# Edge rows fetched by SyncE and ScalarE: 33 tiles of 13 blocks, shared row by row, with byte offsets

## The edit

SyncE and ScalarE now share two or three whole tiles in a block (three in blocks 0, 2, ..., 12 of a turn), 70 rows of each tile by SyncE and 58 by ScalarE. The row numbers are multiplied by 64 once, in the stage that prepares the edges, and stored in a list of their own, so that a row DMA addresses the table as bytes. A register load takes up to 32 numbers in place of 16. Before the norm is ready, SyncE issues the rows of 6 blocks and ScalarE those of 7; SyncE stays 6 blocks ahead after that. ScalarE issues a block's rows at once, not a quarter before each unit. The bounds of TensorE's loaded step numbers (`min_val`, `max_val`) are dropped.

```diff
-BY_HAND = 2
-LOADED = 16
+HAND = 3
+BY_HAND = [3 if b % 2 == 0 else 2 for b in range(RING)]
+SP_ROWS = 70
+ACT_ROWS = P - SP_ROWS
+LOADED = 32
+AHEAD = 6
+EARLY_ROWS = 7

-def fetch_rows(eng, nc, out, table, numbers, a, z, landed):
-    for n in range(a, z, LOADED):
-        _, nums = nc.values_load_multi_w_load_instructions(numbers[:, n:n + LOADED], engines=[eng.engine])
+def fetch_rows(eng, nc, out, table, numbers, landed):
+    count = numbers.shape[1]
+    for n in range(0, count, LOADED):
+        z = min(n + LOADED, count)
+        _, nums = nc.values_load_multi_w_load_instructions(numbers[:, n:z], engines=[eng.engine])
         for j, v in enumerate(nums):
-            eng.dma_start(out[n + j:n + j + 1, :], table[bass.ds(v, 1), :]).then_inc(landed, 16)
+            eng.dma_start(out[n + j:n + j + 1, :].bitcast(U8),
+                          table[bass.ds(v, FEAT * 4)].rearrange("(a f) -> a f", a=1)).then_inc(landed, 16)

+            act.wait_ge(wide_read, 2 * batches)
+            last = typ8[:, :].rearrange("p (b t) -> p b t", t=SPAN)[:, :, SPAN - HAND:]
+            nc.scalar.activation(hand[:, :, :], last, ACT.Copy, scale=float(FEAT * 4)).then_inc(hand_ready, 1)

 # SyncE
             for b in range(RING):
                 sp.dma_start(idx[:, b, :], env.idx1_d[:, b * SPAN:(b + 1) * SPAN]).then_inc(idx_in[b], 16)
-                load_nums(0, b)
             if norm:
                 norm.sp(sp)
+            for b in range(RING):
+                load_nums(slice(b, b + 1), b)
...
+            for b in range(AHEAD):
+                gather(0, b)
             sp.wait_ge(started, 1)
...
-                    gather(i, b)
+                    gather(i + (b + AHEAD) // RING, (b + AHEAD) % RING)
                     sp.wait_ge(scaled, (i * RING + b + 1) * UNITS)

 # GpSimd
-                    gather(i, b, UNIT - BY_HAND)
+                    gather(i, b, UNIT - BY_HAND[b])

 # ScalarE
+            if norm:
+                norm.act_flags(act)
+            for b in range(EARLY_ROWS):
+                gather(0, b)
+            if norm:
+                norm.act_list(act)
+                act.wait_ge(norm.list_read, norm.batches)
+            for b in range(EARLY_ROWS):
+                for u in range(UNITS):
+                    scale(0, b, u, UNIT)
             with act.Fori(0, TURNS - 1) as i:
                 for b in range(RING):
+                    turn, slot = i + (b + EARLY_ROWS) // RING, (b + EARLY_ROWS) % RING
+                    gather(turn, slot)
                     for u in range(UNITS):
-                        gather(i, b, u)
-                        scale(i, b, u, UNIT)
+                        scale(turn, slot, u, UNIT)

 # TensorE
                     _, where = nc.values_load_multi_w_load_instructions(
-                        env.steps[0:1, bass.ds(m * SPAN + g * GROUP, GROUP)], engines=[pe.engine],
-                        min_val=0, max_val=RTILES * GROUP - 1)
+                        env.steps[0:1, bass.ds(m * SPAN + g * GROUP, GROUP)], engines=[pe.engine])
```

More of the change, by code:

```diff
@@ L7 @@
 U16 = mybir.dt.uint16
+U8 = mybir.dt.uint8
 I16 = mybir.dt.int16
@@ L69 @@
 LAST_UNIT = FULL_TILES + 1 - (TILES - UNIT)
-SP_TILE = SPAN - 1
-ACT_TILE = SPAN - 2
-BY_HAND = 2
-LOADED = 16
+HAND = 3
[5 more added lines that the diff above has]
+EARLY_ROWS = 7
+BLOCKS = TILES // SPAN
 UNITS0 = SPAN0 // UNIT
@@ L78 @@
 assert STEPS - (WINS - 1) <= TILES and ACC_WINS >= WINS - 1 + GROUP and WINS0 == SETS * TPW
+assert 0 < AHEAD < RING and 0 < EARLY_ROWS < RING and BLOCKS == TURNS * RING and max(BY_HAND) <= HAND
 assert ROUNDS * PER_ROUND <= GATES and HOLD + 1 < RING and RING0 >= 3
@@ L188, in stage_edges @@
         got = s.sb("got", [P, 2, SPAN // PARTS, P], I32)
+        hand = x_sb[:, :, :].rearrange("p a b -> p (a b)")[:, 0:BLOCKS * HAND].bitcast(I32).rearrange(
+            "p (b t) -> p b t", t=HAND)
         pad = s.sb("pad", [16, (TILES * P - EDGES) // 16], I32)
@@ L202, in stage_edges @@
             "got_turned"), s.sem("got_used")
-        idx0_ready, idx1_ready, wide_turned, wide_read, idx_out = map(s.sem, (
-            "idx0_ready", "idx1_ready", "wide_turned", "wide_read", "idx_out"))
+        idx0_ready, idx1_ready, wide_turned, wide_read, hand_ready, idx_out = map(s.sem, (
+            "idx0_ready", "idx1_ready", "wide_turned", "wide_read", "hand_ready", "idx_out"))
         stored = [s.sem(f"stored{b}") for b in range(2)]
@@ L252, in _ @@
             sp.dma_start(env.idx1_d, typ8[:, :]).then_inc(idx_out, 16)
-            sp.wait_ge(idx_out, 32)
+            sp.wait_ge(hand_ready, 1)
+            sp.dma_start(env.hand_d, hand[:, :, :].rearrange("p b t -> p (b t)")).then_inc(idx_out, 16)
+            sp.wait_ge(idx_out, 48)
             sp.wait_ge(tables_back, 96)
@@ L899, in pe, with act_flags @@
             last.then_inc(self.list_turned, 1)
-    def act(self, act):
+    def act_flags(self, act):
         for n, starts in enumerate(self.keep_sets):
@@ L907, in act, with act_list @@
             self.nc.scalar.copy(self.keep_turned[:, 0:width], self.keep_turn_ps[:, 0:width]).then_inc(self.keep_read, 1)
+    def act_list(self, act):
         view = self.env.big0[:, :].rearrange("q (p k) -> q k p", k=PER)
@@ L1030, in stage_layer @@
         by_node = lambda d: d.rearrange("(w n) f -> n w f", n=P)
+        hand_d = env.hand_d.rearrange("e (b t) -> b t e", t=HAND)
+        table_bytes = table.rearrange("n f -> (n f)").bitcast(U8)
         block = s.block()
@@ L1034, in _, with load_nums @@
         def _(sp):
[L1035 to L1038, removed]
+            def load_nums(at, b):
+                n = BY_HAND[b]
+                for to, a, z in ((env.sp_nums, 0, SP_ROWS), (env.act_nums, SP_ROWS, P)):
+                    sp.dma_start(to[:, b, 0:n, :].rearrange("a t e -> a (t e)"), hand_d[at, HAND - n:, a:z]
+                                 ).then_inc(nums_in[b], 16)
             def gather(i, b):
@@ L1044, in gather @@
                 sp.sem_inc(sp_claimed, 1)
-                fetch_rows(sp, nc, rows[:, b * SPAN + SP_TILE, :], table, env.sp_nums[:, b, :], 0, P, sp_rows[b])
+                for t in range(BY_HAND[b]):
+                    fetch_rows(sp, nc, rows[0:SP_ROWS, (b + 1) * SPAN - BY_HAND[b] + t, :], table_bytes,
+                               env.sp_nums[:, b, t, :], sp_rows[b])
             for b in range(RING):
                 sp.dma_start(idx[:, b, :], env.idx1_d[:, b * SPAN:(b + 1) * SPAN]).then_inc(idx_in[b], 16)
-                load_nums(0, b)
             if norm:
                 norm.sp(sp)
+            for b in range(RING):
+                load_nums(slice(b, b + 1), b)
             sp.dma_start(bias_in[:, :], bias.rearrange("(a c) -> a c", a=1).to_broadcast([P, FEAT])
                          ).then_inc(root_in, 16)
+            for b in range(AHEAD):
+                gather(0, b)
             sp.wait_ge(started, 1)
@@ L1064, in _ @@
                                  ).then_inc(idx_in[b], 16)
-                    load_nums((i + 1) * RTILES, b)
-            for b in range(RING - 1):
+                    load_nums(bass.ds((i + 1) * RING + b, 1), b)
+            for b in range(AHEAD, RING - 1):
                 gather(TURNS - 1, b)
@@ L1085, in _, with gather @@
                 for b in range(RING):
-                    gather(i, b, UNIT - BY_HAND)
+                    gather(i, b, UNIT - BY_HAND[b])
             for b in range(RING):
-                gather(TURNS - 1, b, UNIT - BY_HAND if b < RING - 1 else LAST_UNIT)
+                gather(TURNS - 1, b, UNIT - BY_HAND[b] if b < RING - 1 else LAST_UNIT)
         @block.scalar
         def _(act):
[L1092 to L1103, removed]
+            def gather(i, b):
+                act.wait_ge(nums_in[b], (i + 1) * 32)
+                act.sem_inc(act_claimed, 1)
+                act.wait_ge(free, i * RING + b + 1)
+                act.sem_inc(act_claimed, 1)
+                for t in range(BY_HAND[b]):
+                    fetch_rows(act, nc, rows[SP_ROWS:P, (b + 1) * SPAN - BY_HAND[b] + t, :], table_bytes,
+                               env.act_nums[:, b, t, :], act_rows[b])
             def scale(i, b, u, count):
-                by_hand = BY_HAND if u == UNITS - 1 and count == UNIT else 0
+                by_hand = BY_HAND[b] if u == UNITS - 1 and count == UNIT else 0
                 if u < UNITS - 1:
@@ L1109, in scale @@
                 else:
-                    act.wait_ge(landed[b][u], i * (16 * (UNIT - BY_HAND)) + 16 * (count - by_hand))
+                    act.wait_ge(landed[b][u], i * (16 * (UNIT - BY_HAND[b])) + 16 * (count - by_hand))
                 if by_hand:
-                    act.wait_ge(sp_rows[b], (i + 1) * (16 * P))
-                    act.wait_ge(act_rows[b], (i + 1) * (16 * P))
+                    act.wait_ge(sp_rows[b], (i + 1) * (16 * SP_ROWS * by_hand))
+                    act.wait_ge(act_rows[b], (i + 1) * (16 * ACT_ROWS * by_hand))
                 for j in range(u * UNIT, u * UNIT + count):
```

(18 more changed lines are left out.)

## What the kernel has to compute

```python
x_src = x[src]
for r in range(NUM_RELATIONS):
    msg = msg + jnp.where((edge_type == r)[:, None], x_src @ W[r], 0)
cnt = jnp.zeros((num_nodes, NUM_RELATIONS)).at[dst, edge_type].add(1.0)
norm = 1.0 / jnp.maximum(cnt[dst, edge_type], 1.0)
agg = jax.ops.segment_sum(msg * norm[:, None], dst, num_segments=num_nodes)
return agg + x @ root + bias
```

## Baseline

| | before |
|---|---|
| median of 3 executions | 18338.87 us (18289.29 to 18340.29) |
| profiled execution, time / span | 18246.83 us / 18245.0 us |
| busy: PE, DVE, ACT, POOL | 7678.6, 3705.8, 2971.1, 13098.1 us |
| granted TensorE clock over the span | 0.516 |
| row DMAs issued by ACT, by SP | 26368, 26368 |
| indirect DMAs of POOL in the two layers | 12870 |
| first indirect DMA of the first relational layer | at 1624.91 us |
| ACT has the norm copied and starts on its rows | at 2169.93 us |
| one unit of ACT in steady state: 32 row DMAs, then 16 scalings | 13.80 us, then 3.28 us |
| one load of 16 row numbers by SP (TENSOR_LOAD, median) | 1233 ns |

### Profiler output for the unedited kernel

One profiled execution on the slowest core, in us unless ns is written; L12 is line 12 of the kernel. 1 busy time (PEld: TensorE's weight loads), 2 busy tenths in 40 slices (PEclk: granted clock), 3 DMA queues, 4 the chain that ended last, 5 costly groups with the idle time before them and its releaser, 6 DMA issues. The chain is left out here.

```text
span 18245.0 us, 363864 instructions
## 1 busy us (share of the span) xinstructions
PE 7678.6 (42%) x33299; PEld 6915.0 (38%) x33300; DVE 3705.8 (20%) x4254; ACT 2971.1 (16%) x13733; POOL 13098.1 (72%) x13775
## 2 busy tenths in 40 slices
PE   4443044444444444444445344444444444444443
PEld 2331044444444443343343343434334333343332
DVE  4225711111111111111112111111111111111113
ACT  2001011111111111111111111111111111111111
POOL 4773775777777777777774777777777777777774
PEclk7556555555555555555556555555555555555555
DMA  3213100000000000000002200000000000000001
GB/s 111 53 52 96 13 8 7 8 8 8 8 8 8 8 8 8 8 8 8 8 8 53 24 8 8 8 8 8 8 8 8 8 8 8 8 8 8 8 8 12
DMA packets 811843, 307.11 MB, mean 17 GB/s; under 512 B 509877, under 2 KB 779563, under 8 KB 809153
## 3 DMA queue, kind: packets, MB, share of 16 engines
q0 software_dynamic: 441536, 164.46, 8.2%
q1 hardware_dynamic: 315453, 126.54, 3.0%
q10 hardware_dynamic: 53142, 1.88, 0.2%
HBM read 207.94 MB, written 87.17 MB: 16 GB/s over the span
## 5 line engine op out<-in xcount | busy, mean ns | idle before, releaser
L121 POOL DMA_INDIRECT l_rows<-table,l_idx x12870 | 12228.5, 950 | 4502.7 <-issue 3925.9
L1150 PE MATMUL l_ps<-l_rows,l_hot 128*128 x28160 | 6319.5, 375 | 136.1
L1150 PEld LDWEIGHTS l_ps<-l_rows,l_hot 128*128 128x128 f32 x28160 | 6139.3, 331 | 462.2 <-issue 462.2
L1116 ACT ACTIVATE l_rows<-l_rows,all_big 128x16 f32<-128x16 f32 x13282 | 2728.2, 293 | 13022.6 <-DMA l_rows<-table,l_idx 7045.1
L1147 PE MATMUL l_ps<-l_zero 1*128 1x128 bf16 x1760 | 457.9, 260 | 8902.1 <-issue 8888.0
L1147 PEld LDWEIGHTS l_ps<-l_zero 1*128 1x128 bf16 x1760 | 174.4, 99 | 9040.0 <-issue 9040.0
L1178 DVE TENSOR_TENSOR all_big<-all_big,l_ps 128x128 f32 x1760 | 506.4, 288 | 13222.6 <-PE l_ps L1150 13222.6
L1184 DVE TENSOR_TENSOR l_hot<-l_ps,all_local 128x1024 f32<-128x1024 f32 x1760 | 2124.9, 1218 | 50.4 <-issue 50.0
L121 POOL DMA_INDIRECT s_rows<-table,s_idx x832 | 785.0, 943 | 318.9 <-issue 253.2
L591 PEld LDWEIGHTS s_ps<-s_rows,s_hot 128*128 128x128 f32 x1792 | 382.7, 324 | 85.8 <-issue 85.6
L591 PE MATMUL s_ps<-s_rows,s_hot 128*128 x1792 | 413.7, 424 | 0.0
(11 more groups left out here) (184 smaller groups left out, 1497.0 us busy)
## 6 DMA issues: line engine op xcount, KB each, us to landing
l_rows<-table ACTq DMA_DIRECT2D x26368, 0.1 KB
l_rows<-table SPq DMA_DIRECT2D x26368, 0.1 KB
l_rows<-table,l_idx POOLq DMA_INDIRECT x12870, 2.4
table<-midt_out SPq DMA_DIRECT2D x49, 512.0 KB, 3.3
table<-x1t_out SPq DMA_DIRECT2D x48, 512.0 KB
table<-ed_out SPq DMA_DIRECT2D x48, 320.0 KB
s_rows<-table,s_idx POOLq DMA_INDIRECT x832, 2.5
idx_d<-ed_typ SPq DMA_DIRECT2D x2, 3328.0 KB
```

The source lines that it names most:

```text
L121: pool.indirect_dma_start(out=out[:, j, :], out_offset=None, in_=table, in_offset=bass.IndirectOffsetOnAxis(ap=idx[:, j:j + 1], axis=0)).t ...
L1116: last = nc.scalar.activation(at, at, ACT.Copy, scale=env.big0[:, bass.ds((i * RING + b) * SPAN + j, 1)])
L1150: last = nc.tensor.matmul(sums[g % 2][:, bass.ds((v % GROUP) * FEAT, FEAT)], hot[:, g % 2, j, :], rows[:, bass.ds(v // GROUP, 1), :].rearr ...
```

## Expected

GpSimd's indirect gathers were taken to bound both edge layers and to stay the bound; 137 us (fewer gathers) + 90 us (wait after the norm) - 10 us (new list) = 217 us gained, giving 18,120 us, range 18,040 to 18,310 us.

## Measured

Run time went up by 7.4%.

| | before | after |
|---|---|---|
| median | 18337.31 us (18289.29 to 18340.29, 4 runs) | 19675.82 us (19649.94 to 19699.52, 4 runs) |
| ratio to before | | 1.0736, 95% interval 1.0719 to 1.0754 |
| span of the profiled execution | 18245.0 us | 19653.7 us |
| indirect DMAs of POOL in the two layers | 12870 | 12760 |
| row DMAs by ACT, by SP | 26368, 26368 | 30276, 36540 |

The account below looks back on a forecast made before the run.

Parts of the forecast that it names:

- The loads: SyncE's register loads of row numbers: about 10 us for 8 in a 72 us block, leaving GpSimd the bound.
- ScalarE's loads: ScalarE's register loads of row numbers: 8 us of the about 68 us it needs a block.
- The bound and the gathers: Edge layers: GpSimd's indirect gathers bound both; 110 fewer at 1.25 us each save 137 us, all on the path.
- The cheaper row: SyncE's row DMAs: byte offsets save a register operation and its gap, from some 0.38 to about 0.32 us a row.
- strongest rival: SyncE's rows: offset still costs a register operation, 83 us a block, about 19,400 us; slower by over 0.3% given 0.20.
- The wait after the norm: GpSimd waiting 125 us for TensorE, nearly all after the norm: rows fetched ahead give about 90 us back.
- The sum: Whole kernel: 137 us of gathers plus 90 us of wait less 10 us for a list, 217 us gained.
- the new list: The added list of row numbers as byte offsets: costs some 10 us.
- The dropped bounds: TensorE's step checks: leaving them out shortens its work, which has slack; no gain in time counted.

## Review

### Why the prediction was wrong

The forecast was 18,120 us, faster; the kernel took 19,676 us.

**The main cause** of the loss is where the lists of row numbers start in memory, which makes loading them into registers slow on one tile in each block. Padding them to 72 and 60 numbers a tile, so that each starts at a multiple of 16 bytes, with all else left as it was, brought the changed kernel from 19,676 to 18,069 us. Giving the kernel before, whose lists all started at multiples of 16 bytes, a pitch of 129 numbers in place of 128 made it slower by 1702 us (one run), with loads of 16 numbers at 3.53 us in place of 1.23 us in the blocks that lost their alignment. Padding SyncE's lists alone gave 18,747 us, ScalarE's alone 19,676 us (one run each): SyncE set the pace, with ScalarE's own slow loads close behind.

**The loads: wrong, and this is the step that failed.** The forecast added SyncE's time for a block up from 57 us of rows, "about 10 us for 8 loads" of row numbers and 5 us around them, 72 us in all, under the some 77 us that GpSimd needs. The 10 us are 8 times the 1.23 us of a load of 16 numbers, carried over to loads of 32; where a list starts was not looked at. Measured, a load of 32 numbers is 2.13 us when its list starts at a multiple of 16 bytes in the partition, and 6.74 us when it starts elsewhere. Lists of 70 and 58 numbers put every second one 8 bytes past such a multiple. In the records of the changed kernel from 4000 to 8000 us SyncE's loads take 23 us a block, not 10. Of the 13 us more, some 10 us are the starts, and 3 us the size: with the lists padded, the loads take 13.4 us a block. So SyncE needs some 84 us a block in place of 72 us, and GpSimd ends up waiting for it. ScalarE's loads, put at 8 us, took 19.8 us.

The Trainium skill (Runtime: NRT & Kernel Launch, section Instruction fetch mechanics) states that a TENSOR_LOAD takes about 200 ns a register even in bulk; the loads that it speaks of read HBM, the ones here SBUF. The loads that start 8 bytes past a multiple of 16 agree with it: from 6 to 32 numbers they grow from 1.53 to 6.74 us, 0.200 us a number. The loads that start at a multiple don't: from 0.98 to 2.13 us, 0.044 us a number.

**The bound and the gathers: right, once the lists are padded.** GpSimd was said to be the bound at 1.25 us a gather, and 110 gathers fewer to be worth 137 us. The count and the 0.95 us of one gather came out. In the changed kernel GpSimd was not the bound; in the padded one it was, and its 18,069 us lie inside the forecast range of 18,040 to 18,310 us.

**The cheaper row: right.** A byte offset in place of a row number was to save a register operation on each row, to 0.32 us a row. It did: 0.318 us. The forecast named as its strongest rival that this operation stays, for about 19,400 us. That came nearest to the measured time, and for a reason that did not hold.

**The wait after the norm: sized too small.** GpSimd waited 125 us for TensorE in the kernel before, and the forecast gave 90 us of that back. In the padded kernel this wait is 8.0 us, so 117 us came back.

**The sum: near, and partly by luck.** The forecast gain was 217 us: 137 us, 90 us, and 10 us off for the new list. By the medians the padded kernel gains 235 us (18,304 to 18,069 us). Its parts can be read only from the two profiled executions, which are 160 us apart (18245.0 and 18084.5 us), because the one of the kernel before was faster than all its other runs. There 137 + 117 = 254 us were gained. The new list cost 3 us (first gather at 1627.8 us, before at 1624.9 us), not 10. About 32 us went into the gathers, whose mean rose from 950 to 953 ns; the kernels with one engine's lists padded have the same gathers at 950 ns, so this is not shown to come from the change. Another 55 us, which the sum left out, went into the two layer ends: TensorE's last matmul begins 58 us after ScalarE's last scaling, before 31 us. ScalarE now issues a whole block's rows before it scales three units in a row, which hands TensorE its work in larger lumps; that this is the reason was not tested.

**The dropped bounds: no gain in work, and none needed.** They were to shorten TensorE's work. They did not: eight groups of TensorE at their fastest take 61.6 us, before 61.4 us, and the assert instructions are still in the trace, now at the matmul's line. That TensorE has slack beside GpSimd's 77 us held.

### What to carry to other kernels

Before a list of numbers is cut into parts that an engine loads into registers, work out where each part starts: with starts at multiples of 16 bytes in the partition 32 numbers cost 2.1 us, 8 bytes past one 6.7 us. A split such as 70 and 58 rows needs a pitch of 72 and 60 in memory. And when two engines share the hand work, look at the second one's own sum as well: here both were over the bound, and mending ScalarE alone moved nothing.

### What the runs showed of the hardware

- A register load (TENSOR_LOAD) from SBUF by SyncE or ScalarE depends on its start. At a multiple of 16 bytes: 6 numbers 0.98 us, 16 numbers 1.23 us, 32 numbers 2.13 us. At 4, 8 or 12 bytes past (16 numbers) 3.53 us, and at 8 bytes past 1.53 us for 6 and 6.74 us for 32. ScalarE's are longer by 0.02 us (16 numbers) and 0.11 us (32) at a multiple, and by 0.14 and 0.33 us elsewhere.
- At aligned starts the size hardly mattered to ScalarE between 26 and 32 numbers (2.22 and 2.24 us).
- Whether the row's offset is a byte or a row number decides on one register instruction: 0.318 us a row against 0.408 us on SyncE (0.313 against 0.378 us on ScalarE). SyncE's issue itself takes 225 ns in both.
